# Projecting q, k and v transposed for two tiles at once, in a fused attention and expert-mixture kernel

## The diff under test

q, k and v are projected with the weights stationary and the tokens of both tiles moving, so that they come out transposed. The two halves of each head lie in the two halves of the partitions, by a new order of the weight rows, and the rotation multiplies the swapped halves of the partitions. Only v is transposed, from a copy. The low parts of q and k move from VectorE to GpSimd. Odd units have their transposed probabilities in the score bank. Transposes and values of two units stand together in TensorE's order, and all engines' orders, bank uses and the opening and closing parts are rewritten to suit.

```diff
+        def rope_bank(j):
+            return (b_q[0][:, 0:2 * P], b_q[1], b_q[0])[j]
         def product_banks(p):
-            if p == PAIRS - 1:
-                return [b_s, b_pt]
-            return [b_qkv[:, 0:512], b_qkv[:, 512:1024]] if p == PAIRS - 2 else b_out
-
-        def values_bank(k, t):
-            return b_mix if (k, t) == (PAIRS - 1, 1) else b_o
+            return [b_s, b_mix] if p == PAIRS - 1 else b_q
+
+        def probs_bank(u):
+            return b_pt if u % 2 == 0 else b_s
...
+            def rope_sum(n, j):
+                pool.wait_ge(sm["rope_terms"], 3 * (3 * n + j) + 3)
+                if j == 0 and n > 0:
+                    pool.wait_ge(sm["kT_l"], n)
+                elif n > 0 or j > 1:
+                    pool.wait_ge(sm["qT_l"], 2 * n + j - 1)
+                width = 2 * P if j == 0 else 4 * P
+                dst = k_sum if j == 0 else q_sum
+                nc.gpsimd.tensor_tensor(dst[:, :], rope_cos[:, 0:width], rope_sin[:, 0:width],
                                         ALU.add).then_inc(sm["roped"], 1)
...
+            def k_low(n):
+                pool.wait_ge(sm["kT_h"], n + 1)
+                subtract(kT_lo[:, :, :], k_sum[:, :].rearrange("p (t n) -> p t n", t=2), kT_hi[:, :, :], sm["kT_l"])
+
+            def q_low(n, j):
+                pool.wait_ge(sm["qT_h"], 2 * n + j)
+                rows = slice(2 * (j - 1), 2 * j)
+                subtract(QT_lo[:, :, rows, :], q_sum[:, :].rearrange("p (r b s) -> p b r s", r=2, s=S),
+                         QT_hi[:, :, rows, :], sm["qT_l"])
+
...
+            def k_high(n):
+                act.wait_ge(sm["roped"], 3 * n + 1)
+                nc.scalar.copy(kT_hi[:, :, :].rearrange("p t n -> p (t n)"), k_sum[:, :]).then_inc(sm["kT_h"], 1)
+
+            def q_high(n, j):
+                act.wait_ge(sm["roped"], 3 * n + j + 1)
+                if n > 0 and j == 1:
+                    act.wait_ge(sm["scored"], unit(n - 1, UNITS - 1) + 1)
+                nc.scalar.copy(QT_hi[:, :, 2 * (j - 1):2 * j, :],
+                               q_sum[:, :].rearrange("p (r b s) -> p b r s", r=2, s=S)).then_inc(sm["qT_h"], 1)
+
...
+            def rope(n, j):
+                if j == 0:
+                    dve.wait_ge(sm["kv_done"], n + 1)
+                    dve.wait_ge(sm["v_copied"], n + 1)
+                else:
+                    dve.wait_ge(sm["q_done"], 2 * n + j)
+                if n > 0 or j > 0:
+                    dve.wait_ge(sm["roped"], 3 * n + j)
+                if (n, j) == (0, 0):
+                    dve.wait_ge(sm["const_in"], 16)
+                runs = 8 if j == 0 else 16
+
+                def spread(a):
+                    return a[:, 0:S * runs].rearrange("p (b s) -> p b s", s=S)
+
+                src = spread(rope_bank(j))
+                low_rows, high_rows = slice(0, P // 2), slice(P // 2, P)
+                nc.vector.tensor_tensor(spread(rope_cos), src, cos.unsqueeze(1).broadcast_to([P, runs, S]),
                                         ALU.mult).then_inc(sm["rope_terms"], 1)
-
-            def rope_sines(n, t):
-                q = projected(n, t)[:, 0:D + P].rearrange("p (h d) -> p h d", d=HD)
-                s_out = rope_sin[:, :, :].rearrange("p c (h d) -> p (c h) d", d=HD)
-                for lo, hi in ((0, half), (half, 0)):
-                    nc.vector.tensor_tensor(s_out[:, :, lo:lo + half], q[:, :, hi:hi + half],
-                                            sin[:, lo:lo + half].unsqueeze(1).broadcast_to([P, heads, half]),
+                for to, of in ((low_rows, high_rows), (high_rows, low_rows)):
+                    nc.vector.tensor_tensor(spread(rope_sin)[to], src[of],
+                                            sin[to].unsqueeze(1).broadcast_to([P // 2, runs, S]),
                                             ALU.mult).then_inc(sm["rope_terms"], 1)
-
-            def rope_add(n, t):
-                dve.wait_ge(sm["rope_terms"], 3 * (2 * n + t) + 3)
-                if n > 0 or t > 0:
-                    dve.wait_ge(sm["qT"], 2 * n + t)
-                nc.vector.tensor_tensor(qk[:, :, :], rope_cos[:, :, :], rope_sin[:, :, :],
-                                        ALU.add).then_inc(sm["roped"], 1)
-
-            def q_low(n, t):
-                dve.wait_ge(sm["qT_h"], 2 * n + t + 1)
-                src = b_qkv[:, 0:D].rearrange("p (r b s) -> p b r s", r=REP, b=SEQ_PER_TILE)
-                low(QT_lo[:, t], src, QT_hi[:, t], sm["qT_l"])
-
-            def k_low(n, t):
-                dve.wait_ge(sm["kT_h"], 2 * n + t + 1)
-                low(kT_lo[:, t, :], b_qkv[:, D:D + P], kT_hi[:, t, :], sm["kT_l"])
...
+            def project(n, dst, at):
                 for c in range(C):
-                    if (n, t) == (0, 0):
+                    if n == 0 and at == D:
                         pe.wait_ge(sm["wqkv_l"], c + 1)
-                    last = split_product(projected(n, t)[:, D:QKV],
-                                         [(hT_hi[:, t, c], hT_lo[:, t, c], wqkv_hi[:, c, D:QKV], wqkv_lo[:, c, D:QKV])],
-                                         c == 0, c == C - 1)
-                last.then_inc(sm["kv_done"], 1)
-
-            def transpose_qk(n, t):
-                pe.wait_ge(sm["roped"], 2 * n + t + 1)
-                if (n, t) == (0, 0):
+                    cols = slice(at, at + P)
+                    last = split_product(dst, [(wqkv_hi[:, c, cols], wqkv_lo[:, c, cols],
+                                                hT_hi[:, c].rearrange("p t n -> p (t n)"),
+                                                hT_lo[:, c].rearrange("p t n -> p (t n)"))], c == 0, c == C - 1)
+                return last
+
+            def project_kv(n):
+                pe.wait_ge(sm["hT_l"], 2 * n + 2)
+                if n > 1:
+                    pe.wait_ge(sm["x1_sum"], 2 * (n - 2) + 1)
+                elif n == 1:
+                    pe.wait_ge(sm["rope_terms"], 9)
+                project(n, b_q[0][:, 0:2 * P], D)
+                project(n, b_q[0][:, 2 * P:4 * P], D + P).then_inc(sm["kv_done"], 1)
+
+            def project_q(n, j):
+                if j == 2:
+                    pe.wait_ge(sm["rope_terms"], 9 * n + 3)
+                elif n > 1:
+                    pe.wait_ge(sm["x1_sum"], 2 * (n - 2) + 2)
+                for half in range(2):
+                    last = project(n, rope_bank(j)[:, 2 * P * half:2 * P * half + 2 * P], P * (2 * (j - 1) + half))
+                last.then_inc(sm["q_done"], 1)
+
...
+            def transpose_v(n):
+                pe.wait_ge(sm["v_copied"], n + 1)
+                if n == 0:
                     pe.wait_ge(sm["const_in"], 16)
-                if (n, t) == (0, 1):
-                    pe.wait_ge(sm["qT_l"], 1)
-                    pe.wait_ge(sm["kT_l"], 1)
-                nc.tensor.transpose(b_qkv[:, D:D + P], qk[:, REP, :], ident).then_inc(sm["kT"], 1)
-                for r in range(REP):
-                    last = nc.tensor.transpose(b_qkv[:, P * r:P * r + P], qk[:, r, :], ident)
-                last.then_inc(sm["qT"], 1)
+                else:
+                    pe.wait_ge(sm["oT_l"], 2 * (n - 1) + 1)
+                for t in range(2):
+                    last = nc.tensor.transpose(b_o[:, P * t:P * t + P], vT[:, P * t:P * t + P], ident)
+                last.then_inc(sm["vT"], 1)
...
-                if unit(k, u) > 0:
+                    if t == 0:
+                        pe.wait_ge(sm["kbd_h"], 2 * k + 2)
+                        pe.wait_ge(sm["qT_l"], 2 * k + 2)
+                if unit(k, u) == 0:
+                    pe.wait_ge(sm["wfull_l"], 3)
+                elif u % 2 == 0:
+                    pe.wait_ge(sm["pT_sb"], unit(k, u))
+                else:
                     pe.wait_ge(sm["masked"], unit(k, u))
-                else:
-                    pe.wait_ge(sm["wfull_l"], 3)
...
             def probs_T(k, u):
                 pe.wait_ge(sm["normed"], unit(k, u) + 1)
-                if unit(k, u) > 0:
-                    pe.wait_ge(sm["pT_sb"], unit(k, u))
+                if unit(k, u) == 0:
+                    pe.wait_ge(sm["wfull_l"], C)
+                elif u % 2 == 0:
+                    pe.wait_ge(sm["pT_sb"], unit(k, u) - 1)
                 for b in range(2):
                     for h in range(2):
                         at = HKV * b + 4 * h
-                        last = nc.tensor.transpose(b_pt[:, P * (2 * b + h):P * (2 * b + h) + P],
+                        last = nc.tensor.transpose(probs_bank(u)[:, P * (2 * b + h):P * (2 * b + h) + P],
                                                    att[:, u % 2, at:at + 4].rearrange("p g k -> p (g k)"), ident)
...
-                scores(k, 1)
+                probs_T(k, 0)
                 if k == 1:
-                    fused_product(4)
-                project_q(n, 0, 0)
-                project_q(n, 0, 1)
+                    mix(n, 1)
+                probs_T(k, 1)
+                if pair(k - 2):
```

(317 more changed lines are left out.)

420 lines of the change are left out of this document (145 added, 275 removed).

## The program it belongs to

```python
h = einsum('bct,bcd->bdt', x, weights[cond])
q, k, v = h @ Wq.T, h @ Wk.T, h @ Wv.T            # 512, 128, 128 columns
qr, kr = q*cos + rotate_half(q)*sin, k*cos + rotate_half(k)*sin
attn = softmax(causal(qr @ kr.T / 4)) @ v
x = x + attn @ Wo.T
g = top2_gates(x @ Wr.T + bias_of(language))
m = x @ W.T + 2 * ((x @ A) * g) @ B
x = x + (m @ (W2 + sum_e w_e B_e A_e).T + bias)
```

## Baseline

| | |
|---|---|
| time, median of 3 runs | 308.08 us (307.97 to 308.57) |
| the profiled execution's own time, its span | 308.17 us, 306.1 us |
| TensorE (PE) busy | 296.4 us, 97% of the span |
| VectorE (DVE), ScalarE (ACT), GpSimd (POOL) busy | 65%, 46%, 50% |
| granted TensorE clock | 1.0 throughout |
| chain that ended last | PE 90%, DVE 4%, DMA 2%, others 1% or less |
| one pass over a score bank: GpSimd subtract, VectorE mask, ScalarE exponential | 1.051, 0.681, 0.632 us |

### Its profile

How to read it: one execution, slowest core, us unless ns; L and a number is a source line. 1 busy time by engine, 2 the same in 40 slices (tenths; PEclk the granted TensorE clock), 3 DMA queues, 4 the chain that set the end, 5 groups by cost and what they waited for, 6 DMA issues and landing times.

```text
span 306.1 us, 6113 instructions
## 1 busy us (share of the span) xinstructions
PE 296.4 (97%) x2146; PEld 268.0 (88%) x2146; DVE 197.8 (65%) x496; ACT 141.9 (46%) x359; POOL 151.6 (50%) x138
## 2 busy tenths in 40 slices
PE   6999999899999999999999999999999998999995
PEld 6677888789998999999898989899898997898995
DVE  1696765866566855866486755875486755675463
ACT  1465666554536372554436362636335352725120
POOL 1046667586625563466535572466545663552100
PEclk9999999999999999999999999999999999999999
DMA  7962420402032300411041301321040101303001
GB/s 238 409 246 29 164 55 2 115 13 51 3 90 70 86 4 10 149 49 44 0 120 41 85 3 44 114 52 41 2 120 36 19 0 46 85 0 105 36 34 69
DMA packets 33711, 22.02 MB, mean 72 GB/s; under 512 B 21650, under 2 KB 27922, under 8 KB 33298
## 3 DMA queue, kind: packets, MB, share of 16 engines
q1 hardware_dynamic: 32146, 16.11, 19.2%
q10 hardware_dynamic: 1536, 5.53, 4.7%
HBM read 16.39 MB, written 5.24 MB: 71 GB/s over the span
## 4 chain that ended last, share of the span: by engine, by line
PE 90%; DVE 4%; DMA 2%; ACT 1%; POOL 1%; issue 1%; DVEq 0%; ACTq 0%
PE b_out L973 31%; PE b_qkv L973 25%; PE b_s L973 8%; PE b_po L1065 5%; PE b_po L1049 5%; PE b_mix L983 4%; PE b_out L1135 2%; PE b_qkv L1020 2%; DMA afbf_sb<-afbf_dram 2%; PE b_out L1146 2%; PE b_out L1133 1%; PE b_po L973 1%; PE b_out L1125 1%; DVE rope_sin L639 1%; ACT Kbd_hi L447 1%
## 5 line engine op out<-in xcount | busy, mean ns | idle before, releaser
L297 POOL TENSOR_TENSOR wqkv_raw<-wqkv_raw,rowmax 128x512 f32<-128x512 f32 x32 | 33.6, 1051 | 56.1 <-DVE rowmax L667 56.1
L973 PE MATMUL b_out<-fw_hi,wfull_hi 128*128 128x324 f32 x208 | 49.7, 312 | 0.0
L302 POOL TENSOR_TENSOR wqkv_raw<-wqkv_raw,rowinv 128x512 f32<-128x512 f32 x32 | 33.6, 1050 | 24.6 <-DVE rowinv L675 24.6
L973 PE MATMUL b_qkv<-wqkv_hi,hT_hi 128*128 128x256 f32 (+1 forms) x120 | 40.8, 340 | 0.0
L973 PE MATMUL b_qkv<-wqkv_lo,hT_hi 128*128 128x256 f32 (+1 forms) x120 | 40.7, 339 | 0.0
L973 PE MATMUL b_qkv<-wqkv_hi,hT_lo 128*128 128x256 f32 (+1 forms) x120 | 40.6, 339 | 0.0
L447 ACT ACTIVATE Kbd_hi<-kT_hi,const 128x128 fp32r<-128x128 f32 x128 | 39.3, 395 | 0.0
L461 ACT ACTIVATE wqkv_raw<-wqkv_raw 128x512 f32<-128x512 f32 x32 | 20.2, 632 | 36.7 <-POOL wqkv_raw L297 36.7
L973 PEld LDWEIGHTS b_out<-fw_hi,wfull_hi 128*128 128x128 f32 x208 | 35.8, 188 | 0.7 <-issue 0.2
L314 POOL TENSOR_TENSOR Kbd_lo<-kT_lo,const 128x512 fp32r<-128x512 f32 x32 | 32.6, 1041 | 0.0
L973 PE MATMUL b_out<-fw_lo,wfull_hi 128*128 128x324 f32 x104 | 32.2, 310 | 0.0
(11 more groups left out here) (193 smaller groups left out, 752.3 us busy)
## 6 DMA issues: line engine op xcount, KB each, us to landing
xt<-x_dram SPq DMA_DIRECT2D x16, 256.0 KB, 3.0
wfull<-xT_dram SPq DMA_DIRECT2D x8, 512.0 KB, 3.5
out_dram<-afbf_sb SPq DMA_DIRECT2D x16, 256.0 KB, 2.1
wqkv_raw<-wqkv_dram ACTq DMA_DIRECT2D x4, 384.0 KB, 6.0
w2b_raw<-w2b_dram ACTq DMA_DIRECT2D x1, 1280.0 KB, 10.0
afbf_sb<-afbf_dram ACTq DMA_DIRECT2D x1, 1024.0 KB, 5.7
wfull<-wf_dram ACTq DMA_DIRECT2D x1, 1024.0 KB, 6.8
v_scratch<-vst SPq DMA_DIRECT2D x16, 64.0 KB
```

The lines of the kernel that those rows point to most:

```text
L297: nc.gpsimd.tensor_tensor(att[:, u % 2], att[:, u % 2], m, ALU.subtract).then_inc(sm["shifted"], 1)
L302: nc.gpsimd.tensor_tensor(att[:, u % 2], att[:, u % 2], r, ALU.mult).then_inc(sm["normed"], 1)
L973: last = nc.tensor.matmul(dst, a, b, start=(first and c == 0 and n == 0), stop=(final and c == len(chunks) - 1 and n == 2))
```

## A guess before measuring

TensorE, busy for 97% of the span, was taken to bound the kernel. The sum was 308 - 7 - 1.3 - 1 + 1 + 2.5, about 302 us; predicted 302.0 us, range 297.5 to 307.5 us.

## On the chip

The kernel now needs 4.6% more time.

The changed kernel takes 322.35 us (322.19 to 322.50), the kernel before 308.13 us in the same comparison; the ratio is 1.0459, 95% interval 1.0441 to 1.0477. The profiled span is 320.6 us after 306.1 us.

The account below looks back on a forecast made before the run.

Parts of the forecast that it names:

- I count about 0.3 us a pair, 2.5 us: Steady pairs: cost of tighter hand-overs with little work between them, on a ScalarE queue that also splits q.
- The hand-overs that it did name: Steady pairs: probabilities, values, their split and the output projection following each other closely, about 0.3 us a pair, 2.5 us.
- The named way to a slower kernel: Every pair: GpSimd splits q and k behind softmax passes, TensorE waits 1.3 us, near 310 us; slower overall given 0.17.
- Transposes, and passages between kinds of products: TensorE: q and k transposes go, v's stay, gain 7 us; half as many fp32-to-split passages, gain about 1.3 us.
- The projections kept their pace: TensorE, projections: cost unchanged, about 8.5 us a pair on both sides, 0.12 us a start at 256 columns.
- mixing both tiles first: Opening: the first projection now needs both tiles mixed, charged with 1 us.
- the 2.5 us that the first transposes had waited: Placed in the opening: the first transposes' waits for the rotation, expected to go in part, a gain of 1 us.

## Review

### Why the prediction was wrong

The forecast was 302.0 us, 297.5 to 307.5, and faster; measured were 322.35 us, 14.2 us slower than before.

- **Main cause.** The new order of GpSimd puts its last passes for k and q beside VectorE's small gate steps, which choose and weigh the experts of each token. Those wait out the passes (0.22 us became 1.03 us in the median for the second comparison, 0.21 became 0.83 us for the weighted sum), the gates come late, and TensorE stands still for them in six pairs, 12.9 us together. With these steps' operands moved to PSUM and all orders kept, the kernel took 306.11 us instead of 322.35. With only GpSimd held back until the gates of the first tile were done it took 311.72 us.
- **The step that failed: "I count about 0.3 us a pair, 2.5 us" for new waits.** It looked at probabilities, values and the output projection, and left out the gates, whose chain through VectorE and ScalarE had cost no wait before. In one pair of the kernel before, that chain took 2.3 us from the logits to the gated rows and ended 1.8 us before TensorE wanted them; in one of the changed kernel it starts behind q's rotation, takes 4.0 us and ends 1.8 us too late. The forecast also took the durations of its rows as fixed, though those of VectorE's small steps depend on what GpSimd does at that moment (0.22 or 1.03 us for the same comparison). The hand-overs that it did name were small in the steady pairs as long as nothing in front of them was removed: 1.4 us for copies of probabilities. The named way to a slower kernel, GpSimd's split of q holding up TensorE, 310 us, was the wrong chain: these waits came to 1.8 us, all in the opening.
- **The work removed was sized rightly in sum.** Transposes, and passages between kinds of products, were put at 7 + 1.3 = 8.3 us. TensorE's busy time fell by 5.1 us in the changed kernel, in which about 3.4 us were lost at half clock, and by 8.8 us (296.4 to 287.6) with the gates in PSUM. The two parts were not measured apart. The projections kept their pace, 0.12 us a step.
- **A missing term: the clock.** Two of the stops were followed by over 3 us each at 1.2 GHz, which cost 3.4 us together. No full-clock row of before could show that price.
- **The opening was mis-sized.** It was charged with 1 us for mixing both tiles first, and that wait measured 1.3 us. It was credited with 1 us of the 2.5 us that the first transposes had waited; these waits all went, but 1.4 us of them had stood near the end of the kernel and only 1.1 us in the opening. Left out was the rest: TensorE idled 10.2 us in the first 70 us, where the kernel before idled 3.9 us in its first 57 us. A wait for the fused weight's low part takes 2.7 us, one for probabilities from GpSimd 1.7 us, two for q's low part 1.8 us. The first of these stands behind three VectorE passes stretched to 1.6 us on average by GpSimd; holding GpSimd back shortened it to 0.8 us, yet alone the kernel took 324.02 us, with more time at half clock, and together with the gates in PSUM 305.07 us, within the spread of the 306.11 us without it. What the opening could give back is not shown.
- **The sum of the profiles:** -8.5 us of work (5.1 + 3.4), +3.4 us at half clock, +13.2 us for gates (12.9 in the pairs, 0.3 at the end), +6.3 us in the opening: 14.4 us, where the spans differ by 14.5.

### What to carry to other kernels

Before VectorE work is moved to GpSimd, or GpSimd's order is changed, look at which VectorE steps it will run beside: a step of 0.2 us with two SBUF inputs, or a comparison with a scalar on SBUF data, came to cost a whole GpSimd pass here (1.08 us beside a pass of 1.04 us). For short chains on which TensorE waits, put one operand into PSUM (322.35 became 306.11 us here), or keep GpSimd quiet there (311.72 us). When all orders are rewritten, list every chain that returns to TensorE and what covers it, not only those that the change touches.

### What the runs showed of the hardware that was not expected

- Two engines can slow each other at once: in the opening of the changed kernel VectorE's 128x640 passes took 1.6 us on average instead of 0.81 (two of the three once GpSimd waited), and GpSimd's key blocks beside them 1.63 instead of 1.04 us.
- A comparison of 128x8 with its input in PSUM takes 0.23 us beside a GpSimd pass; with it in SBUF it takes 1.03 us in the median of the changed kernel, and 0.22 us without a pass beside it.
- After stops of about 2 to 3 us the granted clock sometimes fell to half, 1.2 GHz, for over 3 us: in the changed kernel's profiled run after two of the six stops for the gates (2.65 and 1.86 us), but not after one of 2.76 us. After the stop of 2.73 us in its opening the clock stayed; with the gates used later it fell after the same stop. With GpSimd held back in the opening it fell four times, although the idle time was shorter.
